# A graph network's last stage: centred weights, edge variance on ScalarE, another order within a step, four output buffers

## The diff under test

All of it is in the last stage, but for `centre_weights`, which VectorE runs once in the first layer.

- The mean over the output features is taken from each row of the transposed weights, so that the convolved rows have mean zero; the normalizations then have a scale and no bias, and `o_shift` falls away. Group variances are still taken with bn_stats and bn_aggr.
- ScalarE sums the squares of an edge row (`square_edges`); VectorE's `e_stats` and `e_aggregate` fall away, and VectorE scales the edge rows (`e_normalize`), which ScalarE did.
- In TensorE's tile part `sum_tile` comes first; `transpose_x2` comes last in the step. VectorE takes the statistics of a group one step later, between the two tile parts. ScalarE's copy of x2T opens the step and the root closes it.
- Tiles begin at step 6 and not 3. The output has four buffers and not two. The gathers of x2 have a ring of six chunks and not three, and all of them are issued before the first scattered store.
- The first four loads of x2 are issued as soon as their own group is stored.

```diff
@@ -32,8 +32,9 @@
 ZS = 4
 TS = 6
 LEAD = 6
-TILE_LAG = 12
-PUTS_BETWEEN = 9
+OPEN = 6
+TILE_LAG = 8
+RING_X2 = 6
 BN_STEPS = 10
 BATCH_DMAS = 6
 
@@ -55,6 +56,11 @@
     return n // RING + 1
...
+        got_x2 = got + ea
...
+        o_out = row + z_new
...
+            def load_x2(g):
+                q = g % ZS
+                if g >= ZS:
+                    sp.wait_ge(x2_T, g - ZS + 1)
+                else:
+                    sp.wait_ge(z_T, GROUPS * LAYERS)
+                sp.wait_ge(z_stored[g % 2], 16 * (PAIRS * (LAYERS - 1) + g // 2 + 1))
+                sp.dma_start(z[q][:, :], Z[g]).then_inc(x2_in[q], 16)
+
+            def store_out(g):
+                k = g % OS
+                sp.wait_ge(o_up, g + 1)
+                if g == GROUPS - 1:
+                    sp.dma_start(out_tail, o_out[k][0:TAIL_P, :, :]).then_inc(o_stored[k], 16)
+                else:
+                    sp.dma_start(out_groups[g], o_out[k][:, :, :]).then_inc(o_stored[k], 16)
 
             for l in range(LAYERS):
                 if l:
@@ -379,37 +406,20 @@
                         if 0 <= i - 3 < GROUPS:
                             store_h(l, i - 3)
                             store_z(l + 1, i - 3)
-                    elif 0 <= i - 4 < GROUPS:
-                        store_x2(i - 4)
-
-            for k in range(2):
-                sp.wait_ge(z_stored[k], 16 * PAIRS * LAYERS)
-
-            def load_x2(g):
-                q = g % ZS
-                if g >= ZS:
-                    sp.wait_ge(x2_T, g - ZS + 1)
-                else:
-                    sp.wait_ge(z_T, GROUPS * LAYERS)
-                sp.dma_start(z[q][:, :], Z[g]).then_inc(x2_in[q], 16)
-
-            def store_out(g):
-                k = g % 2
-                sp.wait_ge(o_up, g + 1)
-                if g == GROUPS - 1:
-                    sp.dma_start(out_tail, row[k][0:TAIL_P, :, :]).then_inc(o_stored[k], 16)
-                else:
-                    sp.dma_start(out_groups[g], row[k][:, :, :]).then_inc(o_stored[k], 16)
-
-            for g in range(ZS):
-                load_x2(g)
+                    else:
+                        if 0 <= i - 4 < GROUPS:
+                            store_x2(i - 4)
+                        if i >= GROUPS:
+                            load_x2(i - GROUPS)
+
             for g in range(GROUPS + 2):
-                if g + ZS < GROUPS:
+                if ZS <= g + ZS < GROUPS:
                     load_x2(g + ZS)
                 if g >= 2:
                     store_out(g - 2)
+            for k in range(OS):
+                sp.wait_ge(o_stored[k], 16 * len(range(k, GROUPS, OS)))
             for k in range(2):
-                sp.wait_ge(o_stored[k], 16 * PAIRS)
                 sp.wait_ge(out_put[k], 8 * CT * CHUNKS)
 
...
+            def gather_x2(c):
+                q = c % RING_X2
+                if c >= RING_X2:
+                    pool.wait_ge(tile_sum, LAYERS * TILES + STARTS[c - RING_X2] + SIZES[c - RING_X2])
+                for u in range(SIZES[c]):
+                    t = STARTS[c] + u
+                    pool.indirect_dma_start(got_x2[q][:, u, :], None, Z_flat, bass.IndirectOffsetOnAxis(src_i[:, t:t + 1], 0),
+                                            bounds_check=Z_flat.shape[0] - 1, oob_is_err=False).then_inc(x2_src[q], 16)
...
             def put_out(c):
 
                 k = c % 2
-                need = pool.value_load(reach[0:1, (c + 1) * CT - 1:(c + 1) * CT], min_val=16, max_val=16 * PAIRS)
-                for kk in range(2):
-                    pool.wait_ge(o_stored[kk], need)
-                plain(pool)
+                last = (c + 1) * CT - 1
+                for half in range(2):
+                    need = pool.value_load(out_need[0:1, half, last:last + 1], min_val=16, max_val=8 * (PAIRS + 1))
+                    for kk in range(2):
+                        pool.wait_ge(o_stored[2 * half + kk], need)
+                    plain(pool)
                 pool.wait_ge(out_put[k], 16 * CT * (c // 2))
                 pool.wait_ge(e_out, (c + 1) * CT)
                 for t in range(c * CT, (c + 1) * CT):
@@ -514,10 +533,8 @@
                                             bounds_check=NODES - 1, oob_is_err=False).then_inc(out_put[k], 16)
 
             for c in range(NSC):
-                gather_src(LAYERS, c)
-                if 0 <= c - 6 < PUTS_BETWEEN:
-                    put_out(c - 6)
-            for c in range(PUTS_BETWEEN, CHUNKS):
+                gather_x2(c)
+            for c in range(CHUNKS):
                 put_out(c)
 
...
+            def centre_weights():
+
+                dve.tensor_reduce(w_mean[:, 0:1], wcT[:, :], mybir.AxisListType.X, ALU.add)
+                after(dve.tensor_reduce(w_mean[:, 1:2], wcT_self[:, :], mybir.AxisListType.X, ALU.add))
+                after(dve.tensor_scalar(w_mean[:, :], w_mean[:, :], 1.0 / D, None, ALU.mult))
+                dve.tensor_scalar(wcT[:, :], wcT[:, :], w_mean[:, 0:1], None, ALU.subtract)
+                dve.tensor_scalar(wcT_self[:, :], wcT_self[:, :], w_mean[:, 1:2], None, ALU.subtract).then_inc(centred, 1)
...
-            def o_shift(g):
-                k = g % 2
-                dve.wait_ge(o_rec, g + 1)
-                if g >= 2:
-                    dve.wait_ge(o_up, g - 1)
-                shift = dve.scalar_tensor_tensor(ynm[k][:, :], ymv[k][:, :, 0], -1.0, ystd[g % 3][:, :], ALU.mult, ALU.mult)
-                if alone(g):
-                    r = R - 1
-                    shift.then_inc(o_sh, 1)
-                    dve.wait_ge(o_sh, sum(alone(m) for m in range(g + 1)))
-                    dve.wait_ge(o_stored[k], 16 * (g // 2))
-                    dve.tensor_scalar(row[k][:, r, :], psO[g % 3][:, r * D:(r + 1) * D], ystd[g % 3][:, r:r + 1], ynm[k][:, r:r + 1],
-                                      ALU.mult, ALU.add).then_inc(o_nm, 1)
-                else:
-                    shift.then_inc(o_nm, 1)
...
+            def o_rstd(g):
+                dve.wait_ge(o_std, g + 1)
+                dve.reciprocal(ystd[g % 3][:, :], ystd[g % 3][:, :]).then_inc(o_rec, 1)
+
+            def normalize_part(g):
+
+                r = R - 1
+                dve.wait_ge(o_rec, g + 1)
+                dve.wait_ge(o_stored[g % OS], 16 * (g // OS))
+                dve.tensor_scalar(o_out[g % OS][:, r, :], psO[g % 3][:, r * D:(r + 1) * D], ystd[g % 3][:, r:r + 1], None,
+                                  ALU.mult).then_inc(o_part, 1)
...
-            def e_stats(t):
-                c = t // CT
-                dve.wait_ge(e_up, t + 1)
-                dve.bn_stats(estat[c % 2][:, t % CT, :], hd[:, t, :]).then_inc(e_stat, 1)
-
-            def e_aggregate(c):
-                dve.wait_ge(e_stat, (c + 1) * CT)
-                for u in range(CT):
-                    last = dve.bn_aggr(emv[c % 2][:, u, :], estat[c % 2][:, u, :])
-                last.then_inc(e_var, 1)
-
-            def e_rstd(c):
+            def e_reciprocal(c):
+                tiles = slice(c * CT, (c + 1) * CT)
                 dve.wait_ge(e_std, c + 1)
-                dve.reciprocal(estd[c % 3][:, :], estd[c % 3][:, :]).then_inc(e_rec, 1)
-                dve.wait_ge(e_rec, c + 1)
-                if c >= 2:
-                    dve.wait_ge(e_out, (c - 1) * CT)
-                dve.scalar_tensor_tensor(enm[c % 2][:, :], emv[c % 2][:, :, 0], -1.0, estd[c % 3][:, :], ALU.mult, ALU.mult).then_inc(e_nm, 1)
+                dve.reciprocal(e_rstd[:, tiles], e_rstd[:, tiles]).then_inc(e_rec, 1)
+
+            def e_normalize(t):
+                dve.wait_ge(e_rec, t // CT + 1)
+                dve.tensor_scalar(hd[:, t, :], hd[:, t, :], e_rstd[:, t:t + 1], None, ALU.mult).then_inc(e_out, 1)
 
             def tile_step(t):
                 if 0 <= t - 5 < TILES:
                     e_add(t - 5)
-                if 0 <= t - 6 < TILES:
-                    e_stats(t - 6)
                 if 0 <= t < TILES - 1:
-                    inject(LAYERS, t + 1, got)
+                    inject(LAYERS, t + 1)
                 if 0 <= t < TILES:
                     w_add(t)
-                c, u = divmod(t - 7, CT)
+                c, u = divmod(t - 8, CT)
                 if 0 <= c < CHUNKS and u == CT - 1:
-                    e_aggregate(c)
-                c, u = divmod(t - 9, CT)
-                if 0 <= c < CHUNKS and u == CT - 1:
-                    e_rstd(c)
+                    e_reciprocal(c)
+                if 0 <= t - 15 < TILES:
+                    e_normalize(t - 15)
 
             for g, a, b in final_steps():
+                if g >= 2:
+                    o_rstd(g - 2)
                 tile_step(a)
+                if g >= 2 and alone(g - 2):
+                    normalize_part(g - 2)
+                if 1 <= g <= GROUPS:
+                    o_stats(g - 1)
                 tile_step(b)
-                if g < GROUPS:
-                    o_stats(g)
                 if 1 <= g <= GROUPS:
-                    o_rstd(g - 1)
```

(138 more changed lines are left out.)

## What the kernel has to compute

```python
def gin(x, src, dst, edge_attr, ...):          # three layers
    h = x; h_list = [x]
    for l in range(3):
        msg = relu(h[src] + edge_attr)
        z = (1 + eps[l]) * h + segment_sum(msg, dst, 50000)
        u = batch_norm(z @ W1[l] + b1[l])      # over all nodes
        h = relu(relu(u) @ W2[l] + b2[l])
        h_list.append(h)
    return concatenate(h_list, axis=1) @ lin_w + lin_b

x = layernorm(x + gin(x, src, dst, edge_attr, ...))
h = x @ W.T                                     # the last stage
x = layernorm(h + segment_sum(h[src], dst, 50000))   # without scale and bias
```

## Where the time went without the edit

| what | value |
|---|---|
| time, median of 3 | 2676.31 us |
| the profiled execution: its time, its span | 2673.74 us, 2671.9 us |
| busy share over the span: PE, DVE, ACT, POOL | 88%, 45%, 49%, 46% |
| 2450 to 2500 us (steps with tiles), busy of 50: PE, DVE, ACT | 32.60, 31.62, 30.22 us, PE clock 0.90 |
| 2560 to 2650 us (steps without), busy of 90: PE, DVE, ACT | 47.88, 60.94, 60.01 us, PE clock 0.98 |
| VectorE in a step with tiles: e_add, e_stats, inject, w_add | 0.26, 0.28, 0.34, 0.27 us, twice |
| the same step: o_stats, reciprocal, shift, o_aggregate | 0.87, 0.15, 0.16, 0.37 us, once |
| ScalarE in that step: copy_wT, normalize_edges (twice); root, normalize_out, copy_x2T | 0.27, 0.49; 0.28, 1.49, 0.58 us |
| VectorE's idle time from a root to its reciprocal, at 2648.62 us | 0.36 us |
| last plain store of the output issued, last of the seven scattered stores after it, end | 2650.83, 2661.50, 2671.9 us |

### Profiler output for the unedited kernel

One profiled execution on the slowest core, in us unless ns is written; L12 is line 12 of the kernel. 1 busy time (PEld: TensorE's weight loads), 2 busy tenths in 40 slices (PEclk: granted clock), 3 DMA queues, 4 the chain that ended last, 5 costly groups with the idle time before them and its releaser, 6 DMA issues.

```text
span 2671.9 us, 46108 instructions
## 1 busy us (share of the span) xinstructions
PE 2338.9 (88%) x13171; PEld 1695.2 (63%) x13171; DVE 1206.2 (45%) x4638; ACT 1304.2 (49%) x2783; POOL 1226.7 (46%) x1194
## 2 busy tenths in 40 slices
PE   6989869999988979999988979999999997666653
PEld 6989835555548945555548956666666665555543
DVE  5766613333325533333334534444444444666664
ACT  2333346666643346666652324444444443566774
POOL 6777577621127777711117777521111103577222
PEclk9999989999999989999999979999999998888998
DMA  7999758877778848877769847766666665444464
GB/s 239 318 314 340 251 182 286 290 263 249 255 244 270 259 138 291 299 252 257 251 239 271 265 140 240 229 208 203 208 207 204 203 199 173 131 142 140 134 202 134
DMA packets 363939, 609.36 MB, mean 228 GB/s; under 512 B 54443, under 2 KB 94606, under 8 KB 363690
## 3 DMA queue, kind: packets, MB, share of 16 engines
q1 hardware_dynamic: 326058, 534.29, 60.7%
q0 software_dynamic: 37632, 72.11, 9.2%
HBM read 328.73 MB, written 282.50 MB: 229 GB/s over the span
## 4 chain that ended last, share of the span: by engine, by line
PE 64%; POOL 9%; issue 8%; DVE 7%; DMA 5%; ACT 5%; SPq 2%; POOLq 0%; DVEq 0%; ACTq 0%
PE ps L971 18%; PE ps L965 17%; PE ps L990 8%; PE ps L957 5%; PE ps L888 4%; POOL got L446 4%; POOL hd L467 4%; DMA z<-z_rows 3%; PE ps L979 3%; PE ps L933 2%; PE ps L1038 2%; DVE ystat L785 2%; ACT row L1183 2%; PE ps L1049 2%; POOL z_rows L475 1%
## 5 line engine op out<-in xcount | busy, mean ns | idle before, releaser
L467 POOL DMA_INDIRECT hd<-z_rows,dst_i x294 | 293.6, 999 | 971.6 <-DMA z_rows<-z_new 892.4
L965 PE MATMUL ps<-zT,w 128*128 128x512 f32 x1176 | 558.4, 597 | 4.4 <-ACT zT L1103 4.4
L971 PE MATMUL ps<-vT,w 128*128 128x512 f32 x1176 | 553.3, 593 | 0.0
L1114 ACT ACTIVATE vT<-ps,bn_bias,bn_scale 128x512 f32<-128x512 f32 x588 | 457.3, 778 | 52.2 <-PE ps L965 13.0
L693 DVE COPY row<-ps 128x512 f32<-128x512 f32 x196 | 135.5, 692 | 625.7 <-PE ps L979 619.8
L965 PEld LDWEIGHTS ps<-zT,w 128*128 128x128 f32 x1176 | 224.4, 191 | 286.6 <-issue 279.3
L475 POOL DMA_INDIRECT z_rows<-hd,put_i x294 | 288.6, 982 | 113.6 <-issue 82.9
L888 PE MATMUL ps<-xg 128*128 128x128 f32 (+1 forms) x2352 | 318.6, 280 | 21.0 <-DMA xg<-h_rows 21.0
L888 PEld LDWEIGHTS ps<-xg 128*128 128x128 f32 (+1 forms) x2352 | 294.4, 197 | 21.9 <-DMA xg<-h_rows 21.9
L971 PEld LDWEIGHTS ps<-vT,w 128*128 128x128 f32 x1176 | 200.7, 191 | 140.5 <-issue 140.5
L957 PEld LDWEIGHTS ps<-ident,z 128*128 128x128 f32 x1176 | 145.1, 142 | 216.5 <-issue 121.3
(11 more groups left out here) (149 smaller groups left out, 4053.5 us busy)
## 6 DMA issues: line engine op xcount, KB each, us to landing
z<-z_rows SPq DMA_DIRECT2D x392, 256.0 KB
z_rows<-z_new SPq DMA_DIRECT2D x344, 256.0 KB
h_cols<-hT SPq DMA_DIRECT2D x196, 256.0 KB, 2.5
h_rows<-row SPq DMA_DIRECT2D x196, 256.0 KB, 2.8
xg<-h_rows SPq DMA_DIRECT2D x196, 256.0 KB
got<-h_cols SPq DMA_DIRECT2D x98, 256.0 KB
ea<-h_cols SPq DMA_DIRECT2D x98, 256.0 KB
xg<-y_rows SPq DMA_DIRECT2D x98, 256.0 KB
```

Of the source, the lines that this page charges most:

```text
L467: pool.indirect_dma_start(hd[:, t, :], None, rows, bass.IndirectOffsetOnAxis(dst_i[:, t:t + 1], 0), bounds_check=rows.shape[0] - 1, oob_is ...
L965: pe.matmul((psU0, psU1)[c][:, :], w1[:, c * D:(c + 1) * D], zT[n % 2][:, :], start=True, stop=True).then_inc(u_up, 1)
L971: last = pe.matmul(psH[:, :], w2[:, c, :], vT[n % 2][:, c, :], start=c == 0, stop=c == 1)
L1114: act.activation(vT[n % 2][:, c, :], (psU0, psU1)[c][:, :], ACT.Relu, bias=bn_bias[:, c:c + 1], scale=bn_scale[:, c:c + 1]).then_inc(v_up, 1)
```

## Timing with the edit

The kernel now needs 4.2% less time.

The kernel after takes 2566.29 us, the median of 4 runs (2561.86 to 2569.04), against 2678.2 us before (2673.2 to 2684.61): ratio 0.958, 95% interval 0.9563 to 0.9597, 112 us less. It is faster, as forecast, but by more than the range allowed for (2572 at the least).

A forecast was written before the change was run, and what follows sets the result against it. The prediction held that the order of work in VectorE's queue, with no engine full, sets the step. Savings of 42 + 19 + 8 = 69 us took 2676 to about 2607; it predicted 2605 us, between 2572 and 2645.

The forecast's parts named there:

- The step that named this wait: Steps with tiles: VectorE waits at the injection for the one-hot sum; sum first removes both waits, 1.56 us a step.
- the two waits of 0.78 us in a step: VectorE's wait at the injection in each of two tile parts, behind a convolution needing VectorE's addition; both go, 1.56 us.
- The term that was mis-sized: Steps with tiles: 4.4 us a step, so 52 steps go from 271 us to about 229, 42 us less.
- VectorE's queue was taken at 4.1 us: Steps with tiles: VectorE has 3.8 us of work and 4.1 us in all, with about 0.36 us waiting at the root.
- 0.3 us a step was added: Steps with tiles: 4.4 us taken over VectorE's 4.1, since half-clock TensorE still stretches some steps to 6.4 us.
- Steps without tiles: 19 us forecast: Steps without tiles: statistics one step later cut 2.72 us to about 2.3 us; some 46 steps save 19 us.
- The loop is the one that the forecast named: Steps without tiles: root, reciprocal, part, statistics and aggregate remain as the loop, about 2.3 us.
- 8 us forecast for the early loads: Stage start: first transposes stood 10.08 us idle for loads behind all stores; earlier loads give back about 8 us.
- The time behind the last plain store: Kernel end: seven scattered stores after the last store_out, about 21 us, stay.
- The forecast's strongest rival: Whole tile part: TensorE at half clock, 52 steps at 6.4 us, about 2711 us; slower by over 0.5% had chance 0.04.

## Afterwards

### Why the kernel is faster, and why the forecast was too small

**The main cause is the order of work within a step.** With the new order alone, put into the kernel before, the kernel took 2621.1 us, 57 of the 112 us; with everything but the order it took 2664.35 us, 14 us. The other 41 us come only with both together. Putting only the one-hot sum back to the end of TensorE's tile part costs 89 us, more than the 75 that the steps with tiles gained, since the rest of the new order does worse than the old one when the sum stands last (275.1 against 262.9 us). In the 49 steps with tiles VectorE waited 91.9 us for that sum before the change and 12.6 after it. The reason is a ring: VectorE's edge addition frees the bank for a convolution, the convolution stood ahead of the sum in TensorE's queue, and VectorE's next injection waits for the sum. The sum needs only the injection of one tile part earlier, so at the head of the queue it is ready in time.

**The step that named this wait was right; it was not the only ring.** The forecast took the two waits of 0.78 us in a step as what goes. But the sum first alone brought 21 us: TensorE's x2 transposes, which opened the step, then waited 82.1 us for the copy that closed ScalarE's step, and the sum waited behind them. Moving the transposes to the end and the copy to the front opens the second ring; with the group's work alone put back to its old places on the three engines, the kernel took 2600.01 us and a tile step 4.09 us instead of 3.74. The forecast had the whole order in its sum, so this step held in the sum, though not in its account of the parts.

**The term that was mis-sized: 4.4 us for a step with tiles, where 183.1 / 49 = 3.74 us were measured.** It was to give 42 us and gave 74.8 (the forecast counted 52 such steps; 98 tiles, two to a step, are 49). (The mean holds the first step of 7.82 us; most of the others take 3.61.) There are two errors in it.

First, VectorE's queue was taken at 4.1 us, by adding recorded lengths (those in the trace of before, with 0.27 us for each scaling of an edge row, add up to 3.67 us) and 0.36 of waiting. The recorded lengths of its small operations overlap: an edge addition of 0.26 us has its successor start 0.17 us after it. In one step after the change they add to 3.68 us, with 0.60 us of waits to 4.28, while the step lasts 3.60. That is about 0.5 us a step against the 4.1, some 24 us over 49. The distance from start to start stood in the trace of before as well, where the operation behind the edge addition of 2504.97 began 0.17 us after it:

```profile
2505.14 0.28 DVE L826 BATCH_NORM_STATS2 estat<-hd 128x6 f32<-128x128 f32 x1
```

Taken from the measured step instead, the forecast's own figures were 5.06 less 1.56 of waits, less 0.3 of work, plus 0.36 at the root: 3.56 us. The Trainium skill's page "Perfetto Trace Analysis", section "Optimizing Scalar/DVE Operations", says that the write-acknowledgement half of a profiled instruction overlaps with the next one; these rows agree in that they overlap, by 0.09 us.

Second, 0.3 us a step was added because TensorE at half clock had stretched steps to 6.4 us, and that was expected to stay. It did not: in the stretch with tiles the granted clock (third number from the end; the levels are half and full) was 0.87 before and is 1.00 after:

```profile
2290.00:2500.00 210.00, 139.43 (x851) 120.15 (x849) 131.09 (x799) 127.72 (x393) 131.04 (x132) 0.87 0.43 134
```

```profile
2290.00:2440.00 150.00, 118.25 (x909) 107.10 (x908) 124.67 (x711) 120.54 (x507) 107.38 (x108) 1.00 0.61 187
```

With the new order alone it is 0.99, with the sum last again 0.89, with all of the change but the gathers ahead 0.92. The clock is the smaller part: 24 steps before had no matmul of half-clock length and took 4.95 us on average, so 49 of them would be 243 of the 257.9 us; an estimate from these puts about 15 us of the 75 on the clock.

**What holds a step at 3.6 us now is a third ring.** The forecast priced the step by VectorE's queue. In the kernel after, the chain of waits goes in these steps through three engines: from VectorE's edge addition (L846) to TensorE's convolutions and sum, to ScalarE's edge squares and root (`ystd`), and back to VectorE, which opens its step with the reciprocal of that root:

```profile
2303.20 0.27 DVE hd L846
2303.60 0.46 PE ps L1068 x2
2304.17 0.89 PE ps L1057 x8
2305.07 0.22 PE ps L946 x2
2305.29 0.42 PE ps L1068 x2
2306.02 0.40 ACT e_sq L1221 x2
2306.42 0.26 ACT ystd L1161
2306.80 0.27 DVE hd L846
```

That is 3.60 us from one edge addition to the next. In some other steps the chain runs through VectorE's statistics or ScalarE's normalization instead; which of these would be worth shortening was not tried.

**Steps without tiles: 19 us forecast, 29.7 measured.** They take 2.14 us and not 2.3. The loop is the one that the forecast named (part of the normalization, statistics, aggregate, root, reciprocal); the chain of waits of the kernel after repeats it in each step:

```profile
2481.27 0.35 DVE z_new L833
2481.62 0.81 DVE ystat L814 x4
2482.46 0.39 DVE ymv L821 x4
2482.87 0.31 ACT ystd L1161
2483.20 0.19 DVE ystd L826
2483.41 0.35 DVE row L833
```

So the mechanism was right and the size off: 0.58 us less in a step and not 0.42, some 27 us over the forecast's 46 steps. The 29.7 us also hold the steps ahead of the tiles and the last ones. The order gives about half: with the group order undone alone, these steps and the tail take 123.9 us, against 108.5 after and 138.2 before. The other half remains with all else of the change; what of it is the missing shift, the shorter normalization or the four buffers was not separated.

**The beginning: 8 us forecast for the early loads, 10.7 seen.** From the last matmul of the stage before to the first convolution it was 14.7 us and is 4.0. Not all of that is the loads': with the group's work in its old places and the loads early it is 7.9 us, since the first convolution then stands behind a third group of transposes, which waits 3.22 us for its load. So about 7 us are the loads', and the order gives the rest. The time behind the last plain store, about 21 us of scattered stores, stays as forecast (21.1 us before, 21.7 after).

**What the forecast left out: the gathers ahead.** Nine chunks of scattered stores between the gathers make GpSimd's queue 98 x 1.30 + 63 x 1.28 = 208 us long. That fits under 257.9 us of tile steps and not under 183.1. With the gathers as before the kernel took 2595.72 us, 29 us more, with 27.3 us of VectorE waiting for chunks. The trace of before shows no wait of VectorE for a gather that they could remove; in the kernel after they are worth 29 us.

**The sum, as measured in the stage.** The order alone: 410.8 - 350.8 = 60 us in the profiled executions (57 by the medians). From there to the kernel after: 8.9 us at the start, 29.2 us in tile steps (212.3 to 183.1; without the gathers ahead they stay at 213.1), 17.1 us in the others. How the 29.2 us divide between the gathers and the shorter work of ScalarE and VectorE can't be told by these runs: without the gathers ahead the shorter work gives nothing in the steps with tiles, and the gathers ahead with the new order alone were not run (VectorE waited 8.3 us for gathers there). The forecast's strongest rival, TensorE at half clock through the whole stretch and 2711 us, did not come.

### What to carry to other kernels

Where two engines wait for each other in every step, write down for each queue what the operation at its head waits for; an operation that is ready one step earlier than its place belongs at the head, and undoing one such ring can simply show the next, as 21 us for one move and 57 us for all of them did. When a queue's step is priced, add the distances from start to start and not the recorded lengths, or take the waits off a measured step. And when a stretch gets shorter, check the queues that were long enough before: GpSimd's 208 us were free under 258 and cost 29 under 183.

### What the runs showed of the hardware

Leaving the bias out of ScalarE's normalization shortened it. The rows are groups of ScalarE's instructions between 2290 and 2440 us (count, busy us, mean ns), before and then after; the last two belong to the edge squares:

```profile
L1183 ACT ACTIVATE row<-ps,ynm,ystd 128x128 f32<-128x128 f32 x111 | 41.4, 454 | 0.0
```

```profile
L1206 ACT ACTIVATE row<-ps,ystd 128x128 f32<-128x128 f32 x82 | 23.3, 371 | 0.0
L1221 ACT ACTIVATE e_sq<-hd 128x128 f32<-128x128 f32 x83 | 26.2, 315 | 0.0
L1221 ACT ACTIVATION_READ_ACCUMULATOR e_sq<-hd 128x1 f32 x83 | 16.2, 195 | 0.0
```

454 ns with a scale and a bias from SBUF, 371 ns with the scale alone, 83 ns less. The Trainium skill's page "ScalarE: Activation LUTs", section "What ACT_TABLE_LOAD costs", gives about 93 ns for each such operand; the trace agrees roughly. An accumulated square costs a second instruction of 195 ns.

TensorE's busy time alone does not show how much it did, since a matmul takes longer at half clock (a group's eight convolution matmuls took 1.71 us in the chain of before and 0.89 in that of after). With the sum last the granted clock was 0.89, at 92.19 us busy of 150 and waits of at most 1.7 us for VectorE. With the group order as before it was 1.00, at nearly the same busy time and with waits of up to 1.6 us for ScalarE:

```profile
2290.00:2440.00 150.00, 95.90 (x802) 88.44 (x803) 110.35 (x623) 99.66 (x443) 95.94 (x96) 1.00 0.54 167
```

But these are 802 matmuls, where the other had 585. Whether fewer matmuls brought the clock down or the lower clock made them fewer was not tried.
